# Routed experts: the low parts of the weights made on the vector engine in pieces; second attention: scores ahead of values

### Which function is being tuned?

```python
# first layer, routed experts (E = 4, two per token), in the reference over all experts
rh = relu(einsum('bsd,edf->bsef', x, rw1) + rb1)      # D = 256 -> F = 1024
eo = einsum('bsef,efo->bseo', rh, rw2) + rb2          # F = 1024 -> 256
routed = (take_along_axis(eo, topk_i[..., None], axis=2) * topk_w[..., None]).sum(axis=2)
...
# second layer, attention with relative positions (16 heads of 16)
scores = (einsum('bihd,bjhd->bhij', Q, K) + einsum('bihd,ijd->bhij', Q, rel_k)) * inv_sqrt_dk
attn = softmax(scores, axis=-1)
ctx = einsum('bhij,bjhd->bihd', attn, V) + einsum('bhij,ijd->bihd', attn, rel_v)
out = ctx.reshape(B, S, D) @ Wo.T + b_o
```

### What was edited?

In the routed stage Pool no longer subtracts; VectorE makes the low parts of the weights in eight pieces of 512 columns a block, at fixed steps of the block before, and the semaphore counts four per half instead of one. In the second attention the first of the three score tiles of a half step is issued ahead of the values and not behind them.

```diff
+        LOW_AT = {1: [(0, 0)], 3: [(0, 1)], 4: [(0, 2)], 5: [(0, 3)], 6: [(1, 0), (1, 1)], 7: [(1, 2), (1, 3)]}
...
-                    sp.wait_ge(w_lo_ready, 2 * (b - 1) + part + 1)
+                    sp.wait_ge(w_lo_ready, PARTS_W * (2 * (b - 1) + part + 1))
...
-            def split_low(b, part):
-                cols = slice(part * CH, (part + 1) * CH)
-
-                pool.wait_ge(w_hi_ready, PARTS_W * (2 * b + part + 1))
-                pool.tensor_tensor(w_lo[:, b % 2, cols], w_raw[:, part, :], w_hi[:, b % 2, cols].bitcast(F32),
-                                   ALU.subtract).then_inc(w_lo_ready, 1)
...
             gather(0)
-            split_low(0, 0)
             gather(1)
-            split_low(0, 1)
             for b in range(RBLOCKS):
                 if b + 2 < RBLOCKS:
                     gather(b + 2)
-                if b + 1 < RBLOCKS:
-                    split_low(b + 1, 0)
                 if b >= 1:
                     scatter(b - 1)
-                if b + 1 < RBLOCKS:
-                    split_low(b + 1, 1)
...
+            def split_low(b, part, i):
+                cols = slice(part * CH + i * PIECE, part * CH + (i + 1) * PIECE)
+
+                dve.wait_ge(w_hi_ready, PARTS_W * (2 * b + part) + i + 1)
+                dve.tensor_tensor(w_lo[:, b % 2, cols], w_raw[:, part, i * PIECE:(i + 1) * PIECE],
+                                  w_hi[:, b % 2, cols].bitcast(F32), ALU.subtract).then_inc(w_lo_ready, 1)
...
                 for _, b_x, k in turns_at(s):
                     low(b_x, k)
+                if b + 1 < RBLOCKS:
+                    for part, i in LOW_AT.get(f, ()):
+                        split_low(b + 1, part, i)
...
             for h in range(FIRST, LAST + 1):
+                if in_range(h):
+                    scores(h, 0)
                 if in_range(h - 3):
                     values(h - 3)
-                if in_range(h):
-                    scores(h, 0)
                 if in_range(h - 1):
                     turn(h - 1, 0)
                     turn(h - 1, 1)
```

More of the change, by code:

```diff
@@ L1839, in first @@
                     pe.wait_ge(x_lo, 2 * (b + 1))
-                    pe.wait_ge(w_lo_ready, 2 * b + 1)
+                    pe.wait_ge(w_lo_ready, PARTS_W * (2 * b + 1))
                 mm3(pe, bank_of(("h", s)),
@@ L1851, in second @@
                 if f == 0:
-                    pe.wait_ge(w_lo_ready, 2 * b + 2)
+                    pe.wait_ge(w_lo_ready, PARTS_W * (2 * b + 2))
                     if b >= 2:
@@ L1979, in weigh @@
                     last.then_inc(out_ready, 1)
+            for i in range(PARTS_W):
+                split_low(0, 0, i)
             dve.wait_ge(w_in, W_ALL)
@@ L1983, in _ @@
             low(0, 1)
+            for i in range(PARTS_W):
+                split_low(0, 1, i)
             for s in range(STEPS):
```

### Where does the old version spend its time?

The page is one execution under the profiler, slowest core; times in us unless marked ns, Lnnn a source line. Parts: engine busy times, 40 slices in busy tenths (PEclk is TensorE's granted clock), DMA queues, the critical chain, the costliest instruction groups (busy, mean ns, idle before and its releaser), DMA issues. The chain is left out here.

```text
span 4393.3 us, 76081 instructions
## 1 busy us (share of the span) xinstructions
PE 3727.0 (85%) x28076; PEld 3178.8 (72%) x28076; DVE 2082.8 (47%) x5045; ACT 1924.4 (44%) x3854; POOL 1401.0 (32%) x1568
## 2 busy tenths in 40 slices
PE   6888888599995988997877777774999999996989
PEld 5666666499995877886666666663777777775878
DVE  4443454566665344333334343344565556555333
ACT  2333343344443435443444444441555555553454
POOL 0111111233334011352456555552343434342000
PEclk7776998699997999998898899986999999998999
DMA  6665775100002001102333333324988888883000
GB/s 152 137 136 122 148 147 116 36 0 0 0 0 77 16 20 37 31 11 80 89 90 90 100 96 87 92 72 115 214 204 198 198 200 198 198 197 73 1 29 29
DMA packets 338962, 421.53 MB, mean 96 GB/s; under 512 B 49841, under 2 KB 317617, under 8 KB 330177
## 3 DMA queue, kind: packets, MB, share of 16 engines
q1 hardware_dynamic: 314848, 389.04, 36.3%
q0 software_dynamic: 23808, 28.43, 3.8%
HBM read 242.26 MB, written 175.32 MB: 95 GB/s over the span
## 5 line engine op out<-in xcount | busy, mean ns | idle before, releaser
L48 PE MATMUL rt_acc<-rt_w_hi,rt_hid_hi 128*128 128x256 f32 x864 | 267.1, 309 | 199.6 <-DVE rt_hid_lo L1954 199.6
L3031 ACT ACTIVATE a_bias_p<-a_bias_p,a_nmin 128x192 f32<-128x192 f32 x768 | 318.7, 469 | 250.1 <-DVE a_nmin L3148 250.0
L2473 DVE TENSOR_REDUCE t_nmax<-t_natural 128x2 f32<-128x384 f32 x384 | 205.9, 551 | 408.6 <-PE t_natural L2239 408.5
L1954 DVE TENSOR_TENSOR rt_hid_lo<-rt_hid,rt_hid_hi 128x512 fp32r<-128x512 f32 x216 | 273.4, 1275 | 248.3 <-ACT rt_hid L1913 248.2
L2387 ACT ACTIVATE t_pT<-t_flipped 128x384 f32<-128x384 f32 x384 | 180.5, 485 | 472.3 <-PE t_flipped L2257 472.0
L48 PEld LDWEIGHTS rt_acc<-rt_w_hi,rt_hid_hi 128*128 128x128 f32 x864 | 179.0, 207 | 241.9 <-DVE rt_hid_lo L1954 234.4
L3148 DVE CUSTOM_DVE_ANT_0 a_bias_p<-a_natural,a_bias_p 128x192 f32<-128x192 f32 x768 | 228.9, 355 | 214.6 <-PE a_natural L2843 213.0
L1602 DVE TENSOR_TENSOR moe_hid_lo<-moe_hid,moe_hid_hi 128x512 fp32r<-128x512 f32 x192 | 136.8, 714 | 350.5 <-ACT moe_hid L1441 350.4
L1802 POOL DMA_INDIRECT h<-rt_outb,rt_table x108 | 170.4, 1578 | 366.6 <-PE rt_banks L50 262.5
L1439 ACT ACTIVATE moe_hid_hi<-moe_banks,moe_b_now 128x512 fp32r<-128x512 f32 x192 | 132.4, 690 | 321.3 <-PE moe_banks L50 320.7
L1791 POOL TENSOR_TENSOR rt_w_lo<-rt_w_raw,rt_w_hi 128x2048 fp32r<-128x2048 f32 x54 | 260.8, 4840 | 19.8 <-ACT rt_w_hi L1887 19.4
(11 more groups left out here) (358 smaller groups left out, 11583.7 us busy)
## 6 DMA issues: line engine op xcount, KB each, us to landing
rt_w_raw<-in_moe_w SPq DMA_DIRECT2D x54, 1024.0 KB, 4.9
skew_s<-a_rband SPq DMA_DIRECT2D x64, 768.0 KB, 4.6
a_punsk<-skew_p SPq DMA_DIRECT2D x128, 381.0 KB, 6.3
a_bias_p<-skew_s SPq DMA_DIRECT2D x256, 96.0 KB, 4.0
skew_p<-a_bias_p SPq DMA_DIRECT2D x256, 96.0 KB, 2.5
stack<-t_q SPq DMA_DIRECT2D x192, 112.0 KB, 2.3
stack<-t_k SPq DMA_DIRECT2D x192, 112.0 KB, 2.3
t_qs<-stack SPq DMA_DIRECT2D x64, 336.0 KB, 5.1
```

The lines of the kernel that those rows point to most:

```text
L48: pe.matmul(out, lh, rh, start=start and k == 0, stop=False, skip_group_check=skip)
L1954: dve.tensor_tensor(hid_lo[:, s % 4, :], hid[:, s % 2, :], hid_hi[:, s % 4, :].bitcast(F32), ALU.subtract).then_inc(h_lo, 1)
L2473: dve.tensor_reduce(out, natural[:, u % 2, 0:GT].rearrange("p (i k) -> p i k", i=2), AX.X, ALU.max, negate=True).then_inc(max_done, 1)
L3031: act.activation(tile, tile, ACT.Exp, bias=nmin[:, n % 2, t, 2 * i + e:2 * i + e + 1], scale=-1.0).then_inc(exp_done, 1)
```

### How long did it take before?

| quantity | before |
|---|---|
| median of 3 runs | 4392.02 us |
| lowest and highest run | 4368.25 and 4417.03 us |
| the profiled execution | 4395.38 us, span 4393.3 us |
| granted TensorE clock, mean | 0.912 |
| TensorE matmul busy | 3727.0 us (85%) |
| VectorE busy | 2082.8 us (47%) |
| ScalarE busy | 1924.4 us (44%) |
| Pool busy | 1401.0 us (32%) |

### What was predicted before the run?

The prediction took TensorE's waits for VectorE's hidden low part to set the routed stage's pace. From 4392 us it took 199 for the routed stage and 20 for the second attention, giving 4173, lowered to 4165; range 4100 to 4230.

### Faster or slower?

Change in run time: -3.7%.

| quantity | before | after |
|---|---|---|
| median | 4380.14 us (4 runs) | 4223.81 us (4 runs) |
| lowest and highest run | 4360.43 and 4417.03 us | 4196.97 and 4249.72 us |
| ratio after to before, 95% interval | | 0.963 (0.9577 to 0.9683) |
| span of the profiled execution | 4393.3 us | 4247.5 us |
| routed stage | 912.4 us | 779.1 us |

The routed stage is measured from the first to the last start of the second product's matmuls on the low weights, the second attention from the first to the last start of the matmuls of the scores on `q_even`. They lose 133.3 and 28.3 us, 161.6 together, which is 3.7% of 4380 and agrees with the ratio. The two spans differ by only 145.8 us, mainly because the first attention, which the change doesn't touch, took 760.6 us in this profile and 735.6 in the one before.

The account below looks back on a forecast made before the run.

Parts of the forecast that it names:

- VectorE is held by Pool's long subtractions: Routed stage: VectorE's 128x512 subtraction takes 1275 ns, against 714 in the shared stage, because Pool runs 54 subtractions of 4840 ns.
- All 199.6 us of waits for the hidden low part, divided by 54 subtractions, come from Pool: Routed stage: TensorE's 80 waits, 199.6 us, were put down to Pool's 54 subtractions, 3.7 us each, and should go.
- The pace of the shared stage as a stand-in, 912 us to 713: Routed stage: at the shared stage's 0.176 us per matmul instead of 0.225, it would take about 713 us, 199 less.
- The shared stage has no long subtraction on Pool: Shared stage: VectorE's 714 ns for the 128x512 subtraction was taken as its time with no long Pool subtraction.
- TensorE's gaps and its lower clock are both in the ratio of the two paces: Routed against shared stage: 0.225 us per matmul at clock 0.90 against 0.176 at 0.96 covers both idle time and clock.
- 216 pieces fall into VectorE's idle time: Routed stage: pieces of 0.71 us, 154 us in all, should fit, as VectorE is busy 117 of 300 us.
- The early scores fill 20 of the 26.5 us that the values wait in the second attention: Second attention: early scores fill the values' wait for their last operand; 20 of 26.5 us was counted as gain.
- The sum: Whole kernel: 4392 - 199 - 20 = 4173 us, then set a little lower, to 4165.
- The slower end, 4526 us: Whole kernel: Pool not the cause, 154 us of pieces ahead of hidden low parts; slower by over 1% given 0.02.

### Why was the prediction right in kind and 59 us too low?

The main cause of the measured gain is that VectorE no longer stands still while Pool subtracts. With 54 useless subtractions put back on Pool, on a tile that nobody reads, the routed stage went from 779.1 back to 931.8 us (912.4 before the change), and the kernel to 4363.66 us, from 4223.81. The measured time is inside the stated range, 4100 to 4230 us, by 6 us, and two of the four runs lie above it; that it is inside is partly luck.

- *VectorE is held by Pool's long subtractions.* Right. The hidden low part takes 691 ns without them, 1275 before the change, 1248 with the useless ones. The Trainium skill's page "SBUF — State Buffer", section "Who interferes with whom", says that a VectorE instruction with two SBUF inputs contends with a GpSimd instruction that reads SBUF. The traces agree: the hidden low part has two SBUF inputs and was stretched from 0.69 to 5.37 us beside a Pool subtraction of 5.11 us.
- *All 199.6 us of waits for the hidden low part, divided by 54 subtractions, come from Pool.* This is the step that failed. Listed one by one, the 80 waits before are of two kinds: 27 stand right behind a low part that Pool had stretched, most of them 4.0 us, 108.9 us in all; 53 stand behind one of ordinary length, most of them 1.77 us, 90.7 us in all, and had another cause. The change took away the first kind and left the second, which grew to 101.5 us in 54 waits. In nearly every block only one of the two subtractions met a hidden low part; the other ran while VectorE waited for other engines anyway. An average over 54 that came out plausible (3.7 us) hid this.
- *What the 54 waits that were left come from.* ScalarE and VectorE took the turned tokens of the next block ahead of the hidden values of the next step, twice a block, and TensorE had too little to do until then. With the turned tokens read one step later, and nothing else changed, the waits were 0.7 us, the stage 628.3 us and the kernel 4052.97 us, a ratio of 0.9313 to the kernel before.
- *The pace of the shared stage as a stand-in, 912 us to 713.* Too good by 66 us: measured 779.1. The shared stage has only 20.4 us of waits for its own hidden low part, the routed stage kept 101.5. Because the shared pace has some waits in it, the forecast then went 8 us lower, to 4165; that took it that the routed stage would keep none. When it did keep none, with the turned tokens read later, it took 628.3 us, well under 713.
- *The shared stage has no long subtraction on Pool.* Not so, though little hung on it. Pool makes eight of them there, of 4.5 us, and one hidden low part beside one of them was held too, for 4.95 us; in the mean of 714 ns over 192 it hardly shows. The kernel before, Pool's group and then the two instructions (start, us):

```profile
L1255 POOL TENSOR_TENSOR moe_w_lo<-moe_w_raw,moe_w_hi 128x2048 fp32r<-128x2048 f32 x8 | 36.4, 4545 | 0.6
```
```profile
1591.46 4.95 DVE L1602 TENSOR_TENSOR moe_hid_lo<-moe_hid,moe_hid_hi 128x512 fp32r<-128x512 f32 x1 [6.43 <-ACT moe_hid L1441]
...
1591.32 4.54 POOL L1255 TENSOR_TENSOR moe_w_lo<-moe_w_raw,moe_w_hi 128x2048 fp32r<-128x2048 f32 x1
```

- *TensorE's gaps and its lower clock are both in the ratio of the two paces.* Right in kind. Over the whole stage TensorE's busy time for the same matmuls fell from 715.8 to 678.5 us as the granted clock rose from 0.90 to 0.95, beside the 98 us of waits: 37 and 98 make the 133 within 2 us. With the turned tokens read later, and no waits left, the busy time is 627.3 us at 1.00.
- *216 pieces fall into VectorE's idle time.* Right but for one piece in eight. They take 0.684 us each, 148 us in all, and with the turned tokens read later TensorE had 0.7 us of waits beside all of them. In the changed kernel the piece of step 1 stands in a chain that TensorE waits for: the wait ahead of step 2 went from 1.77 to 2.37 us in nearly all of the 26 blocks, 46.4 to 61.7 us in all. So some 15 of the 101.5 us that were left came with the change; that piece was not moved alone.
- *The early scores fill 20 of the 26.5 us that the values wait in the second attention.* A little low: 28.3 us (911.5 to 883.2), with the waits of the values at 1.1 us. With the scores put back behind the values the stage took 910.4 us again.
- *The sum.* 199 and 20 us less were forecast for the two stages, 133 and 28 came. The kernel took 4223.81 us, 59 above 4165: 66 too many in the routed stage and the 8 taken off at the end, less 8 in the second attention, make 66; the forecast started from 4392 us, 12 above the 4380.14 that the kernel before has with its fourth run. The 5 us left are within the spread of the runs.
- *The slower end, 4526 us*, would have needed the long low part to have another cause than Pool, and all the pieces to stand in front of TensorE's waits; neither was so.

### What carries over to other kernels?

Where two engines can hold each other, count the collisions on the path that sets the end, not the instructions of the one that holds. Before all waits for one instruction are given to one cause, sort them by length and look at one of each kind: here a total of 199.6 us was two causes, of 109 and 91 us. The second one, the order of two reads on ScalarE and VectorE, was worth 150.8 us of the stage once the first was gone, which had been worth 133.3; it was not tried in the kernel before. A stage that does the same arithmetic is a fair guide to pace only if its order around the waits is the same too.

### What did the hardware show that was not expected?

Four Pool subtractions of 128x512 in a row held VectorE for as long as one of 128x2048: 5.78 us beside 5.52 us of four, against 5.37 beside 5.11. VectorE did not get in between two of them; eight in a row held it for 10.64 us. Where Pool waited for the end of one subtraction before it started the next, VectorE did get one instruction in between two of them; this was seen once, with the useless subtractions, and why is not shown. In all three kernels in which Pool subtracts in the routed stage, every held low part of the hidden values ended 0.55 to 0.57 us after the record of the Pool subtraction that held it.

A wait costs TensorE more than its length. The 101.5 us of waits that were left were taken away by reading the turned tokens later, and the stage lost 150.8 us: TensorE's busy time for the same matmuls also fell, from 678.5 to 627.3 us, as the granted clock of the stage went from 0.95 to 1.00. No wait that was left had been longer than 2.4 us.
